# Softmax scaling after the context product, sums spread through DRAM, one context block, first norm and context split on GpSimd

### What is the reference?

```python
def reference(x, adj, W, Wq, bq, Wk, bk, Wv, bv, Wo, bo):
    h = relu(layernorm(x))
    agg = (adj @ h) / maximum(adj.sum(-1, keepdims=True), 1e-6)
    x = x + relu(concatenate([h, agg], -1) @ W.T)
    h = relu(layernorm(x))
    q, k, v = heads(h @ Wq.T + bq), heads(h @ Wk.T + bk), heads(h @ Wv.T + bv)
    attn = softmax(q @ k.T * 32 ** -0.5 * (adj + adj), -1)    # 8 heads of 256 x 256
    ctx = merge_heads(attn @ v)
    return x + ctx @ Wo.T + bo
```

### What does the change do?

- The exponentials are transposed unscaled, one slot earlier (slot g - 2 in place of g - 3), and their copies out of PSUM come one slot earlier too. An exponential waits for the transposes of two heads before. The row sums of a whole batch are collected as 16 columns of one 128 x 128 tile.
- One transpose for each batch brings the sums to 16 rows, one reciprocal inverts them, SyncE stores the rows in DRAM, and four broadcasting loads bring them back as a tile of the context's shape. VectorE multiplies the context by it.
- The context of a batch is one block of 32 matmuls at slot 4, where it was two blocks of 16 at slots 2 and 4.
- The high part and the remainder of the scaled context are made on GpSimd, at slots 6 and 7.
- The first norm's last step (y1) moves from VectorE to GpSimd, with a small negation of the mean ahead of it. GpSimd's other work moves by slots.
- SyncE restacks heads 1 to 3 together, behind the loads and the store; the mask's copy comes an iteration later in its program.

```diff
--- before.py
+++ after.py
...
@@ -133,10 +135,14 @@
         v_sb = [sb(f"v_sb{p}", [P, T, F]) for p in range(2)]
         masked = [sb(f"masked{p}", [P, T, N]) for p in range(2)]
         row_max, neg_max = sb("row_max", [P, 2, T]), sb("neg_max", [P, 2, T])
-        row_sum, inv_sum = sb("row_sum", [P, 2, T]), sb("inv_sum", [P, 2, T])
+        row_sums = [sb(f"row_sums{p}", [P, P]) for p in range(2)]
+        inv_rows = sb("inv_rows", [H * T, P])
+        inv_wide = sb("inv_wide", [P, T, N])
+        inv_dram = nc.dram_tensor("inv_dram", (G, T, T, P), F32, kind="Internal").ap()
         probs = [sb(f"probs{p}", [P, T, N]) for p in range(2)]
-        attn = [sb(f"attn{p}", [P, T, N]) for p in range(2)]
-        attn_t = sb("attn_t", [P, H, T, N])
+        ctx_norm = sb("ctx_norm", [P, T, N])
+        attn_t_first = [sb(f"attn_t_first{p}", [P, G, T, N]) for p in range(2)]
+        attn_t_last = sb("attn_t_last", [P, G, T, N])
         ctxt = (sb("ctxt_hi", [P, T, N], F32R), sb("ctxt_lo", [P, T, N], F32R))
         out_sb = [sb(f"out_sb{p}", [P, T, F]) for p in range(2)]
 
...
@@ -249,7 +259,24 @@
                         load_first_layer()
                 if there(i):
                     m = i
-                    stack(m, 1)
+
+                    wait_dma(sp, s_adjq, m)
+                    pass_waits(sp, s_passed)
+                    wait_count(sp, s_masked, m, H, -H)
+                    pass_waits(sp, s_passed)
+                    sp.dma_start(mask[m[1] % 2][:, :, :], adjq_sb[m[1] % 2][:, :, :]).then_inc(s_mask[m[1] % 2], 16)
+                if there(i, -2):
+                    m = shifted(i, -2)
+
+                    wait_dma(sp, s_inv_out, m)
+                    pass_waits(sp, s_passed)
+                    wait_count(sp, s_ctx_norm, m, 1, 0)
+                    pass_waits(sp, s_passed)
+                    for j in range(G):
+                        sp.dma_start(inv_wide[D * j:D * j + D, :, :],
+                                     inv_dram[j, :, :, :].rearrange("f t q -> f (t q)")
+                                     .unsqueeze(0).to_broadcast([D, T, N]))\
+                          .then_inc(s_inv_wide[m[1] % 2], 16)
                 if there(i, 2):
                     m = shifted(i, 2)
 
@@ -275,19 +302,8 @@
                     if at_start(m, 1):
                         load_second_layer()
                 if there(i):
-                    m = i
-                    stack(m, 2)
-                if there(i, 1):
-                    m = shifted(i, 1)
-
-                    wait_dma(sp, s_adjq, m)
-                    pass_waits(sp, s_passed)
-                    wait_count(sp, s_masked, m, H, -H)
-                    pass_waits(sp, s_passed)
-                    sp.dma_start(mask[m[1] % 2][:, :, :], adjq_sb[m[1] % 2][:, :, :]).then_inc(s_mask[m[1] % 2], 16)
-                if there(i):
-                    m = i
-                    stack(m, 3)
+                    for j in range(1, G):
+                        stack(i, j)
                 if there(i, 1):
                     m = shifted(i, 1)
 
@@ -297,6 +313,16 @@
                         wait_count(sp, s_part, m, 1, 1)
                         pass_waits(sp, s_passed)
                     stack(m, 0)
+                if there(i, -1):
+                    m = shifted(i, -1)
+
+                    wait_count(sp, s_inv, m, 1, 1)
+                    pass_waits(sp, s_passed)
+                    if there(m, -1):
+                        wait_dma(sp, s_inv_wide, shifted(m, -1), INV_INC)
+                        pass_waits(sp, s_passed)
+                    sp.dma_start(inv_dram.rearrange("g f t q -> (g f t) q"), inv_rows[:, :])\
+                      .then_inc(s_inv_out[m[1] % 2], 16)
             run(sp, iteration)
 
             for p in range(2):
@@ -345,22 +371,31 @@
 
             def attn_transposed(i, g):
 
-                wait_count(pe, s_attn, i, H, g + 1)
+                wait_count(pe, s_exp, i, H, g + 1)
                 wait_count(pe, s_attn_copied, i, H, g - 1)
-                transposed(ps_t[g % 2], attn[g % 2]).then_inc(s_attn_t, 1)
+                transposed(ps_t[g % 2], probs[g % 2]).then_inc(s_attn_t, 1)
+
+            def sums_transposed(i):
+
+                wait_count(pe, s_exp, i, H, H)
+                wait_count(pe, s_ctx_norm, i, 1, 0)
+                if at_start(i, 0):
+                    pe.wait_ge(s_bias_copied, 1)
+                nc.tensor.transpose(ps_ctx[:, 0, :P], row_sums[i[1] % 2][:, :], ident[:, :]).then_inc(s_sums_t, 1)
 
             def warm(count):
 
                 for n in range(count):
                     mm(ps_t[1][:, n % T, :P], ident[:, :], ident[:, :], start=True, stop=True)
 
-            def context(i, ft):
-
-                for c in range(T):
-                    for j in range(G):
-                        h = G * ft + j
-                        last = mm(ps_ctx[D * j:D * j + D, ft, :], v_sb[i[1] % 2][:, c, D * h:D * h + D],
-                                  attn_t[:, h, c, :], start=(c == 0), stop=(c == T - 1))
+            def context(i):
+
+                for ft, attn_t in enumerate((attn_t_first[i[1] % 2], attn_t_last)):
+                    for c in range(T):
+                        for j in range(G):
+                            h = G * ft + j
+                            last = mm(ps_ctx[D * j:D * j + D, ft, :], v_sb[i[1] % 2][:, c, D * h:D * h + D],
+                                      attn_t[:, j, c, :], start=(c == 0), stop=(c == T - 1))
                 return last
 
             def output_bias():
@@ -388,6 +423,8 @@
                                       (s_v_copied, shifted(m, 2)),
                                       (s_added, shifted(m, -1)))
                         product(ps_front[0], ctxt, W, first_m=WO).then_inc(s_out, 1)
+                    if g == 1 and there(i, -1):
+                        sums_transposed(shifted(i, -1))
                     if g == 1 and there(i, 3):
                         m = shifted(i, 3)
 
@@ -404,7 +441,9 @@
                         m = shifted(i, -1)
 
                         wait_count(pe, s_attn_copied, m, H, H)
-                        context(m, 1).then_inc(s_ctx, 1)
+                        wait_count(pe, s_v_copied, m, 1, 1)
+                        wait_count(pe, s_inv, m, 1, 1)
+                        context(m).then_inc(s_ctx, 1)
                     if g == 5 and there(i, 3):
                         m = shifted(i, 3)
 
@@ -429,8 +468,8 @@
                         wait_count(pe, s_h2t_lo, m, 1, 1)
                         bank_read(pe, (s_h2t_lo, m), (s_h1t_lo, shifted(m, 1)), (s_k_lo, shifted(m, -1)))
                         product(ps_front[2], W, h2t, first_s=WK).then_inc(s_k, 1)
-                    if head_there(i, g - 3):
-                        attn_transposed(i, g - 3)
+                    if head_there(i, g - 2):
+                        attn_transposed(i, g - 2)
                     if g == 0 and there(i, 2):
                         m = shifted(i, 2)
 
@@ -452,15 +491,6 @@
                                       (s_self_copied, shifted(m, 1)),
                                       (s_v_copied, shifted(m, -1)))
                         product(ps_front[0], h2t, W, first_m=WV).then_inc(s_v, 1)
-                    if g == 2 and there(i, -1):
-                        m = shifted(i, -1)
-
-                        wait_count(pe, s_attn_copied, m, H, G)
-                        wait_count(pe, s_v_copied, m, 1, 1)
-                        wait_count(pe, s_ctx_lo, m, 1, 0)
-                        if at_start(m, 0):
-                            pe.wait_ge(s_bias_copied, 1)
-                        context(m, 0).then_inc(s_ctx_half, 1)
                     if g == 4 and there(i, 3):
                         m = shifted(i, 3)
 
@@ -486,6 +516,7 @@
         def _(act):
             copy = ACT.Copy
 
+            act.wait_ge(s_sums_set, 2)
             def rounded_weights(first, last):
 
                 nc.scalar.activation(w_hi[:, first:last, :], w_raw[:, first:last, :], copy).then_inc(s_w_hi, 1)
@@ -498,32 +529,35 @@
             def exponentials(i, g):
 
                 p = g % 2
+                m = shifted(i, g // H)
+                column = T * T * (g % G) + T * (g // G)
                 wait_count(act, s_negmax, i, H, g + 1)
-                wait_count(act, s_attn, i, H, g - 1)
+                wait_count(act, s_attn_t, i, H, g - 1)
+                if g % H == 0:
+                    wait_count(act, s_sums_t, m, 1, -1)
                 for t in range(T):
                     last = nc.scalar.activation(probs[p][:, t, :], masked[p][:, t, :], ACT.Exp,
                                                 bias=neg_max[:, p, t:t + 1], scale=SCALE2,
-                                                accum_out=row_sum[:, p, t:t + 1])
+                                                accum_out=row_sums[m[1] % 2][:, column + t:column + t + 1])
                 last.then_inc(s_exp, 1)
 
             def attn_copy(i, g):
 
```

(153 more changed lines are left out.)

### What does the profiler show before the change?

How to read it: one execution, slowest core, us unless ns; L and a number is a source line. 1 busy time by engine, 2 the same in 40 slices (tenths; PEclk the granted TensorE clock), 3 DMA queues, 4 the chain that set the end, 5 groups by cost and what they waited for, 6 DMA issues and landing times.

```text
span 631.6 us, 21369 instructions
## 1 busy us (share of the span) xinstructions
PE 608.5 (96%) x5554; PEld 555.4 (88%) x5554; DVE 556.8 (88%) x2149; ACT 542.3 (86%) x1606; POOL 461.0 (73%) x1000
## 2 busy tenths in 40 slices
PE   7779999999999999999999999999999999999975
PEld 6778999999999999999999999999999999999764
DVE  5789999999998999999999999999999999998763
ACT  3349998989998898999888899988889988888995
POOL 3358778787778787777878777887877787876673
PEclk9999999999999999999999999999999999999999
DMA  5375565655666665566565555656555555654520
GB/s 183 89 197 142 155 168 149 184 134 148 154 158 166 158 165 132 148 164 163 149 175 152 135 145 166 169 147 173 152 135 155 158 166 158 177 151 117 127 75 35
DMA packets 50997, 94.30 MB, mean 149 GB/s; under 512 B 9233, under 2 KB 9234, under 8 KB 50962
## 3 DMA queue, kind: packets, MB, share of 16 engines
q1 hardware_dynamic: 50962, 93.89, 56.0%
HBM read 26.74 MB, written 8.39 MB: 56 GB/s over the span
## 4 chain that ended last, share of the span: by engine, by line
PE 88%; DVE 4%; issue 3%; ACT 3%; POOL 2%; POOLq 0%; DMA 0%; DVEq 0%; ACTq 0%; SPq 0%
PE ps_front L314 48%; PE ps_t L323 17%; PE ps_s L341 10%; PE ps_ctx L362 9%; PE ps_front L323 4%; ACT probs L504 2%; DVE masked L632 1%; POOL rstd L828 1%; DVE y L619 0%; DVE stats L603 0%; POOL attn L803 0%; DVE kq L763 0%; DVE l_sum L670 0%; ACT attn_t L514 0%; DVE out_sb L660 0%
## 5 line engine op out<-in xcount | busy, mean ns | idle before, releaser
L803 POOL TENSOR_SCALAR attn<-probs,inv_sum 128x256 f32<-128x256 f32 x512 | 255.8, 512 | 109.8 <-DVE inv_sum L642 41.8
L504 ACT ACTIVATE probs<-masked,neg_max 128x256 f32<-128x256 f32 x512 | 256.7, 507 | 52.9 <-POOL neg_max L793 51.5
L632 DVE CUSTOM_DVE_ANT_0 masked<-ps_s,mask 128x256 f32<-128x256 f32 x512 | 193.9, 416 | 24.3 <-PE ps_s L341 13.1
L323 PE MATMUL ps_t<-ident,attn 128*128 128x128 f32 x1024 | 155.8, 274 | 7.1 <-ACT attn_t L514 5.3
L514 ACT ACTIVATE attn_t<-ps_t 128x512 f32<-128x512 f32 x256 | 151.3, 591 | 0.5 <-PE ps_t L323 0.5
L323 PEld LDWEIGHTS ps_t<-ident,attn 128*128 128x128 f32 x1024 | 116.6, 140 | 21.9 <-issue 13.4
L341 PE MATMUL ps_s<-kq_stack 96*128 96x256 f32 x512 | 119.0, 314 | 0.0
L504 ACT ACTIVATION_READ_ACCUMULATOR probs<-masked,neg_max 128x1 f32 x512 | 99.9, 195 | 0.0
L341 PEld LDWEIGHTS ps_s<-kq_stack 96*128 96x128 f32 x512 | 77.7, 191 | 12.9 <-DVE row_max L632 12.3
L314 PE MATMUL ps_front<-w_hi,h1t_hi 128*128 128x256 f32 x256 | 74.6, 291 | 1.0 <-DVE h1t_lo L647 0.9
L314 PE MATMUL ps_front<-h2t_hi,w_hi 128*128 128x256 f32 x256 | 72.1, 281 | 1.7 <-DVE h2t_lo L728 1.7
(11 more groups left out here) (75 smaller groups left out, 1519.0 us busy)
## 6 DMA issues: line engine op xcount, KB each, us to landing
kq_stack<-kq SPq DMA_DIRECT2D x384, 128.0 KB, 2.7
x_sb<-x SPq DMA_DIRECT2D x32, 256.0 KB, 2.8
adjt_sb<-adjt SPq DMA_DIRECT2D x32, 256.0 KB, 4.3
adjq_sb<-adjq SPq DMA_DIRECT2D x32, 256.0 KB, 2.9
mask<-adjq_sb SPq DMA_DIRECT2D x32, 256.0 KB, 2.3
out<-out_sb SPq DMA_DIRECT2D x32, 256.0 KB, 2.8
w_raw<-w SPq DMA_DIRECT2D x2, 256.0 KB, 3.5
w_raw<-wq SPq DMA_DIRECT2D x1, 256.0 KB, 5.4
```

Of the source, the lines that this page charges most:

```text
L323: last = nc.tensor.transpose(dst[:, f, t * P:t * P + P], src[:, t, f * P:f * P + P], ident[:, :])
L504: last = nc.scalar.activation(probs[p][:, t, :], masked[p][:, t, :], ACT.Exp, bias=neg_max[:, p, t:t + 1], scale=SCALE2, accum_out=row_sum ...
L632: last = v.tensor_tensor_reduce(out=masked[p][:, t, :], in0=ps_s[p][:, t, :], in1=mask[m][:, t, :], scale=1.0, scalar=LOWEST, op0=ALU.mult ...
L803: last = gp.tensor_scalar(attn[p][:, t, :], probs[p][:, t, :], inv_sum[:, p, t:t + 1], 0.0, ALU.mult, ALU.add)
```

### How long did it take before?

| what | value |
|---|---|
| time, median of 3 runs | 635.02 us (634.85 to 635.38) |
| the profiled execution's own time | 633.49 us |
| its span in the profile | 631.6 us |
| TensorE matmul busy | 608.5 us (96%), 5554 matmuls |
| VectorE busy | 556.8 us (88%) |
| ScalarE busy | 542.3 us (86%) |
| GpSimd busy | 461.0 us (73%) |
| DMA | 94.30 MB, queue 1 busy 56.0% of 16 engines' span |
| chain that ended last | PE 88%, DVE 4%, issue 3%, ACT 3%, POOL 2% |

### Did it help?

The edit cost 6.7% of the run time.

The changed kernel takes 677.15 us (median of 4 runs, 676.22 to 678.25) against 634.93 us before: ratio 1.0668, 95% interval 1.0646 to 1.0691. It is 42 us slower. The profiled execution took 678.25 us, with a span of 676.5 us.

The account below looks back on a forecast made before the run. The prediction took TensorE to bound the kernel before the change. It set likeliest +5 us for the steady batches, about +1 us for the last batch and +0.5 us for the fill, and forecast 640.5 us, range 631 to 650.

Parts of the forecast that it names:

- TensorE's wait for the remainder: Before each batch's output product: 0.3 to 0.7 us; net +0.15 to +0.5 us a batch, +4 to +14 us in all, likeliest +5.
- its savings: On TensorE, one context block instead of two saves about 0.25 us a batch, one more transpose costs 0.12 us; alone -4 us.
- the draining: In the last batch, the DRAM round trip, hidden elsewhere, and the slower split add about 1 us.
- the filling: At the start of the run, the first norm, slower on GpSimd, costs an estimated 0.5 us more.
- this chain: From the transposes behind the first-layer product to GpSimd's remainder: links of 4.5 us, with hand-overs about 5.0 us.
- The prediction's own sum: In a steady batch, the remainder ends at 316.9 us, where TensorE wants its output product at 316.17 us.
- the hand-overs: Between the links from transposes to remainder: five, of an estimated 0.1 us each.
- The forecast for the other side: VectorE and GpSimd, relieved, deliver the remainder in time and the saved context block stands alone: 632 us; faster had chance 0.24.

### Why was the prediction wrong?

The prediction was 640.5 us, 631 to 650 us: TensorE's wait for the remainder, less its savings, at +5 us, the draining at +1 us and the filling at +0.5 us. Measured were 677.15 us.

**The main cause.** The change made the kernel 42 us slower (634.93 to 677.15 us), and 25 us of it is one wait that repeats in every steady batch: TensorE's output product waits for the remainder of the context, the last link of a chain that the change made longer. Another 17 us lie in the draining of the pipeline, and 3 us in one disturbance near 150 us. From the end of the transposes behind the first-layer product to the start of the output product it was 4.25 us before and 5.24 us after, and the distance of two batches grew from 18.57 to 19.54 us. In each of the 18 batches between 200 and 560 us the product starts 0.05 or 0.14 us behind the remainder's end. Two experiments shortened the chain. With the scaling of the context moved ahead of the degree sum on VectorE the kernel took 654.25 us, with a batch of 18.80 us; with four buffers for the exponentials in place of two, so that an exponential no longer waits for the transposes of two heads before, it took 665.29 us, with a batch of 19.13 us.

**Right: the mechanism.** The prediction named this chain in its links: the exponential that now waits for transposes, the masked scores of head 7, the scaling on VectorE, the rounding and the slower remainder on GpSimd. The trace has each of them. The remainder took 1.27 us on GpSimd where the same subtraction took 0.68 us on VectorE before:

```profile
312.19 0.68 DVE L734 TENSOR_TENSOR ctxt_lo<-ps_ctx,ctxt_hi 128x512 fp32r<-128x512 f32 x1
```

The prediction had that price. The Trainium skill (GPSIMD Engine Reference, section 2.1, Instruction dispatch) says that on GpSimd an operation with two inputs reads them in turn through one port; the trace agrees, with 0.62 us for the rounding, which has one input, and 1.27 us for the remainder, which has two, over the same 128 x 512.

**Wrong: the size of the steady wait.** The prediction's own sum put the end of the chain 0.73 us behind the moment that TensorE wants it. It then widened this to 0.3 to 0.7 us and took as likeliest a total of +5 us, which is less than its own sum: 0.73 less the expected net saving of 0.13 us, over 28 batches, is +17 us. Measured were 0.99 us in the batch shown. The missing 0.25 us are the hand-overs: the links themselves took 4.46 us against 4.5 in the sum, and what lies between them 0.78 us against five times an estimated 0.1 us. That from ScalarE to VectorE is 0.27 us by the trace, and that from VectorE to GpSimd 0.22 us (the scaling ended at 310.62 us, the rounding began at 310.84 us). No row gave a reason to go below the sum. Its last addition slips as well: +5, +1 and +0.5 us on 635.0 us give 641.5 us, not 640.5.

**Wrong: the saving set against it.** The prediction subtracted 0.25 us a batch for one context block in place of two, and added 0.12 us for the transpose of the sums. The part of the batch in which both lie, from the output product to the transposes behind the next first-layer product, took 14.3 us before and 14.3 us after, so no net saving shows. With the scaling ahead of the degree sum and the restack of head 1 earlier, the kernel took 649.31 us, and a batch took 18.71 us, more than the 18.57 us before. There the context block did save 0.29 us and the extra transpose cost 0.11 us, but the steps from scores to the next matmul took 0.31 us more. The largest part is one step, from the scores in slot 3 of a batch's eight slots to the transposes behind them, 0.58 us on average where it was 0.34 us before; TensorE waits there in every second batch for ScalarE's copy. In the changed kernel that step was 0.48 us, and with four buffers for the exponentials in place of two it was 0.33 us, though the context block was gone there too. So the step got longer by the exponential's wait for the transposes, which the prediction charged to the long chain only. The forecast for the other side, 632 us if only the remainder came in time, was not reached. The two edits and the four buffers together were not run.

**Wrong: the draining.** The prediction allowed 1 us for the end of the run, for the round trip and the slower split of the last batch. The time from the 27th output addition to the end grew from 71.2 to 88.1 us, and from the last scores to the end from 15.4 to 26.0 us. The last three distances between output additions alone grew from 33.0 to 47.7 us. The changed kernel's chain of waits at the end shows the way (start us, us, what; the last line is the last output product of the kernel before):

```profile
656.41 2.93 PE ps_front L340 x12
...
660.45 0.96 DVE inv_rows L706
...
661.56 1.34 DMA inv_dram<-inv_rows
...
663.87 1.30 SPq L276
...
665.21 1.98 DMA inv_wide<-inv_dram
...
667.27 0.70 DVE ctx_norm L777
...
668.18 0.62 POOL ctxt_hi L905
...
668.84 1.31 POOLq L88
...
670.20 2.94 PE ps_front L340 x12
...
626.58 1.72 PE ps_front L314 x12
```

The transpose of the last batch's sums stands in TensorE's program behind the output product of the batch before it. So, as the chain reads, the two late contexts of the end add up: the first must be scaled, split and multiplied before the second's sums may even be inverted. TensorE idles for 2.69 us ahead of the product at 656.41 us and for 6.31 us ahead of the one at 670.20 us, and its clock falls. Its windows in the same trace are these, and the last line is one of the kernel before:

```profile
655.00:661.00 6.00, 4.59 (x21) 4.45 (x21) 1.24 (x2) 2.17 (x6) 1.36 (x2) 0.50 0.00 0
...
668.00:676.00 8.00, 2.93 (x12) 2.63 (x12) 0.69 (x1) 0.00 (x0) 1.88 (x2) 0.53 0.08 33
...
616.00:632.00 16.00, 8.48 (x81) 6.27 (x79) 4.74 (x16) 7.95 (x24) 4.96 (x13) 1.00 0.09 34
```

The products ran at a granted clock of 0.50 and 0.53, so that an output product takes 2.93 us where the last one before the change, at a granted clock of 1.00, took 1.72 us. The Trainium skill (TensorE: Matmul & The Clock Gate, What's actually happening) describes a gate that halves the rate of an array that has been idle, 1.2 in place of 2.4 GHz; the trace agrees, with a stretch at 0.50 behind TensorE's idle times here. The round trip is the smaller part. With the store and the loads of the inverse sums left out, so that the softmax scaling was missing from the output, the time from the last scores to the end was 24.1 us instead of 26.0 us, and the kernel took 671.62 us, at the same 19.56 us for a batch. How the other 8.7 us of that time divide between the program's order and the clock was not run; two output products at half rate are 2.4 us of them.

**Too high: the filling.** The prediction charged 0.5 us for the first norm on GpSimd. Its last step took 560 ns there against 554 ns on VectorE, and the first output addition came at 77.0 us against 77.3 us before: no cost shows.

**Left out: the restack.** The prediction said nothing of the restack of K and Q, which the new order of SyncE's queue issues later. TensorE does wait for it in the trace, but in the steady batch that wait lay in the shade of the longer one: with the store and the loads of the inverse sums left out, TensorE's list had no wait for the restack, and the batch took 19.56 us as against 19.54 us. Issuing the restack of head 1 earlier alone made the kernel slower (688.02 us), because the adjacency load behind it came later and the scaling waited for the degree sum, which needs that load. Once the scaling had moved ahead of the degree sum, the median went from 654.25 us down to 649.31 us with the same edit, with ranges that overlap. In the changed kernel the wait for the restack is also the disturbance near 150 us, in which TensorE waited 2.13 us for the restack, and the granted clock was 0.57 from 156 to 160 us:

```profile
154.94 0.51 PE L367 MATMUL ps_s<-kq_stack 96*128 96x256 f32 x2 [2.13 <-DMA kq_stack<-kq]
```

```profile
156.00:160.00 4.00, 4.00 (x23) 4.00 (x22) 1.14 (x5) 1.57 (x5) 1.45 (x2) 0.57 0.41 90
```

**Open.** With the scaling ahead of the degree sum and the restack of head 1 earlier the kernel is still 14 us slower than before. Its span is 20.2 us longer than that before: about 2.5 us up to the first output addition, 6.0 us in the next 26 batches, and 11.8 us behind them. The steady batch was taken apart; of the draining only the round trip was.

### What carries over to other kernels?

When an engine is full and the change relieves the others, look for the chain that leads back to the full engine, and add it up link by link from one point of its program to the next: here 4.25 us became 5.24 us, and 117 us less work on GpSimd bought nothing. Believe the sum. Before you subtract a saving of the full engine, look for other waits that the change brings outside the chain: here a saving of 0.29 us was met by an extra transpose and by steps that had become longer. Where a loop's program has a long way from one batch to its output, count the last batches by themselves: there the chain was exposed in full, here for each of the last two batches.

### What did the runs show of the hardware that was not expected?

- A reciprocal of the sums as 16 x 128 took 941 ns on VectorE, where one of 128 x 2 took 153 ns: the same 2,048 sums of a batch cost 0.94 us in one instruction, and 1.22 us (8 x 0.153) in eight, so gathering them saved little. The trace has it as

```profile
L706 DVE RECIPROCAL inv_rows<-ps_ctx x32: 940/941/946, 61.0 to 660.4; 16x128 f32<-16x128 f32 x32
```

- Issuing the four broadcasting loads took 1.78 us of SyncE's queue in the middle of the kernel and 2.57 us in the last batch, about as long as the 1.98 us that the last of them took to land. The store of 8 KB landed in 1.3 to 1.4 us.
